# Five key projections of a decoder layer from fp32 to split fp32r, in an 8-core Trainium2 kernel

## What was changed

Key matrices 3 to 7 join the split ones: ScalarE and VectorE split them, and TensorE multiplies each 128x128 block in three fp32r products with 128 columns moving instead of one fp32 product. The splits are placed among the others in the orders of ScalarE and VectorE, and the raw slot of such a matrix is free once it is split. The 16 terms of the last layer's weight sums are issued two or three in each of groups 1 to 6, not in blocks of four ahead of the groups and in groups 1 and 2; their turning moves from groups 1 to 4 to groups 3, 4, 5 and 7; the first four bias additions move behind the splits of key 5.

```diff
-WSUM = 4
+EXTRA = {2: [("key", 6)], 3: [("value", 6)], 4: [("key", 7)]}
+SUMS = {1: 3, 2: 3, 3: 3, 4: 3, 5: 2, 6: 2}
+TURN_WEIGHTS = {3: 0, 4: 1, 5: 2, 7: 3}
...
-SPLITS = [m for m in range(NM) if MATRICES[m][0] == "out" or MATRICES[m][0] == "value" and 0 < MATRICES[m][1] < NG - 1]
+SPLIT_KEYS = range(3, NG)
+SPLITS = [m for m, (kind, g) in enumerate(MATRICES) if kind == "out" or kind == "value" and 0 < g < NG - 1 or kind == "key" and g in SPLIT_KEYS]
...
                 own_exps(6)
+                hi(("key", 3), 0)
+                hi(("key", 3), 1)
                 own_exps(7)
...
+                hi(("key", 4), 0)
+                hi(("key", 4), 1)
                 hi(("value", 4), 0)
+                values_out(3)
                 hi(("value", 4), 1)
-                values_out(3)
+                hi(("key", 5), 0)
                 rows_out(3)
-                hi(("value", 5), 0)
+                hi(("key", 5), 1)
                 values_out(4)
                 qT_out(0)
+                hi(("value", 5), 0)
                 hi(("value", 5), 1)
...
-                    if i == 3:
-                        hi(("value", 6), 0)
-                        hi(("value", 6), 1)
-                    hi(("out", i - 1), 0)
+                    for matrix in EXTRA.get(i, []):
+                        hi(matrix, 0)
+                    if i not in EXTRA:
+                        hi(("out", i - 1), 0)
                     qT_out(i)
-                    if i <= DC:
-                        weights_hi(i - 1)
+                    if i in TURN_WEIGHTS:
+                        weights_hi(TURN_WEIGHTS[i])
+                    for matrix in EXTRA.get(i, []):
+                        hi(matrix, 1)
+                        hi(("out", i - 1), 0)
                     hi(("out", i - 1), 1)
...
-                sum_weights(0)
-                sum_weights(1)
+                lo(("key", 5), 0)
+                lo(("key", 5), 1)
+                dve.wait_ge(s_madd, 1)
+                for i in range(POS):
+                    make_bias(i)
...
+                    sum_terms(SUMS.get(i, 0))
...
+                def project_split_turned(m, dst, rows_hi, rows_lo, heads):
+
+                    if heads[0] == 0:
+                        pe.wait_ge(s_lo, split_count(m, 1))
+                    for h in heads:
+                        for c in range(DC):
+                            weights_hi, weights_lo = (columns(t, m, c)[:, h * DH:(h + 1) * DH] for t in (split_hi, split_lo))
+                            nc.tensor.matmul(dst[:, h * P:(h + 1) * P], weights_hi, rows_hi[:, c, :], start=c == 0, stop=False)
+                            nc.tensor.matmul(dst[:, h * P:(h + 1) * P], weights_hi, rows_lo[:, c, :], start=False, stop=False)
+                            ins = nc.tensor.matmul(dst[:, h * P:(h + 1) * P], weights_lo, rows_hi[:, c, :], start=False, stop=c == DC - 1)
+                    return ins
...
-                    if kind == "key":
+                    if kind == "key" and m in PLACE:
+                        ins = project_split_turned(m, dst, cT_hi, cT_lo, quarters)
+                    elif kind == "key":
                         ins = project_turned(m, dst, ctx, quarters)
```

More of the change, by code:

```diff
@@ L132, in decoder_layer @@
         qT, bases = share([("qT", [P, NWIN, P], F32R)], [("bases", [P, NK, DC, D], I8)])
-        probsT, wsum = share([("probsT", [P, 2, REP * P], F32)], [("wsum", [P, WSUM, D], F32)])
+        probsT, wsum = share([("probsT", [P, 2, REP * P], F32)], [("wsum", [P, DC, D], F32)])
         probs, xprobs, xprobsT = share([("probs", [P, PROBS, REP, P], F32)], [("xprobs", [P, 2, GH, P], F32), ("xprobsT", [P, BANK], F32)])
@@ L478, in heads_lo, with sum_terms @@
                     nc.vector.tensor_tensor(head_lo[:, i % 2].rearrange(flat), headPS, head_hi[:, i % 2].rearrange(flat).bitcast(F32), ALU.subtract).then_inc(s_hlo, 1)
[L480 to L486, removed]
+                terms = iter([(o, k) for o in range(DC) for k in range(NK)])
+                def sum_terms(n):
+                    for o, k in islice(terms, n):
+                        if (o, k) == (0, 0):
+                            dve.wait_ge(s_ffn, 32)
                         if k == 0:
-                            nc.vector.tensor_scalar(wsum[:, o % WSUM, :], bases[:, k, o, :], alphas[:, k, o:o + 1], None, ALU.mult).then_inc(s_w, 1)
+                            nc.vector.tensor_scalar(wsum[:, o, :], bases[:, k, o, :], alphas[:, k, o:o + 1], None, ALU.mult).then_inc(s_w, 1)
                         else:
                             dve.wait_ge(s_w, NK * o + k)
-                            nc.vector.scalar_tensor_tensor(wsum[:, o % WSUM, :], bases[:, k, o, :], alphas[:, k, o:o + 1], wsum[:, o % WSUM, :], ALU.mult, ALU.add).then_inc(s_w, 1)
+                            nc.vector.scalar_tensor_tensor(wsum[:, o, :], bases[:, k, o, :], alphas[:, k, o:o + 1], wsum[:, o, :], ALU.mult, ALU.add).then_inc(s_w, 1)
                 def weights_lo(o):
@@ L559, in _ @@
                 own_max(7)
+                lo(("key", 3), 0)
                 own_probsT_out(6)
+                lo(("key", 3), 1)
                 dve.wait_ge(s_mask, 16)
@@ L565, in _ @@
                 lo(("value", 3), 0)
-                dve.wait_ge(s_madd, 1)
-                make_bias(0)
                 own_attn_out(1)
@@ L570, in _ @@
                 kT_out(3)
-                make_bias(1)
+                lo(("key", 4), 0)
+                lo(("key", 4), 1)
                 lo(("value", 4), 0)
-                make_bias(2)
-                lo(("value", 4), 1)
-                make_bias(3)
                 dve.wait_ge(s_used, NUMBER[("own_out", 0)] + 1)
@@ L591, in _ @@
                 nc.vector.tensor_tensor(x[:], x1[:], norm[:], ALU.add).then_inc(s_resid, 1)
+                lo(("value", 4), 1)
                 kT_out(4)
-                sum_weights(0)
-                sum_weights(1)
+                lo(("key", 5), 0)
[3 more added lines that the diff above has]
+                    make_bias(i)
                 lo(("value", 5), 0)
@@ L602, in _ @@
                         kT_out(5)
-                        sum_weights(2)
                     if i == 3:
@@ L611, in _ @@
                     normalise(i - 1)
[L612 to L615, removed]
+                    for matrix in EXTRA.get(i, []):
+                        lo(matrix, 0)
+                    if i not in EXTRA:
+                        lo(("out", i - 1), 0)
                     probsT_out(i - 1)
-                    if i <= DC:
-                        weights_lo(i - 1)
+                    if i in TURN_WEIGHTS:
+                        weights_lo(TURN_WEIGHTS[i])
+                    for matrix in EXTRA.get(i, []):
+                        lo(matrix, 1)
+                        lo(("out", i - 1), 0)
                     lo(("out", i - 1), 1)
@@ L621, in _ @@
                         make_bias(i)
-                    if i == 2:
-                        sum_weights(3)
                 bias_max(NG - 1)
@@ L838, in turn_weights @@
                         pe.wait_ge(s_wlo, o)
-                    turn(weightTurnPS, wsum[:, o % WSUM, :]).then_inc(s_wturn, 1)
+                    turn(weightTurnPS, wsum[:, o, :]).then_inc(s_wturn, 1)
                 pe.wait_ge(s_ones, 1)
@@ L887, in _ @@
                     turn_probs(i - 1)
-                    if i <= DC:
-                        turn_weights(i - 1)
+                    if i in TURN_WEIGHTS:
+                        turn_weights(TURN_WEIGHTS[i])
                     scores(i)
```

## The computation

```python
h_q = (rms(x) @ w_q.T).reshape(b, lq, 32, 128)      # w_q, w_k, w_v: 4096 x 512
h_k = (ctx @ w_k.T).reshape(b, lk, 32, 128)
h_v = (ctx @ w_v.T).reshape(b, lk, 32, 128)
score = softmax(where(mask, einsum('bqhd,bkhd->bhqk', h_q, h_k) + position_bias, -inf))
out = hidden + einsum('bhqk,bkhd->bqhd', score, h_v).reshape(b, lq, 4096) @ w_out.T
W_q = sum(alphas * bases, axis=0)                   # 4 x 512 x 512, int8 signs
y = x + layernorm(x) @ W_q.T
```

## Where the time went without the edit

| what | value |
|---|---|
| runs | 173.14 and 195.23 us (median 184.19) |
| profiled execution: time | 174.58 us |
| its span on the slowest core | 172.8 us (cores 167.1 to 172.8) |
| PE busy | 163.8 us, 95% |
| DVE busy | 114.0 us, 66% |
| ACT busy | 73.6 us, 43% |
| DVE lo half (L405), 28 of them | 1219 ns each |
| ACT hi half (L283), 28 of them | 1054 ns each |
| chain of waits | PE 81%, DMA 12%, SPq 3% |

### One profiled run, no edit

The page is one execution under the profiler, slowest core; times in us unless marked ns, Lnnn a source line. Parts: engine busy times, 40 slices in busy tenths (PEclk is TensorE's granted clock), DMA queues, the critical chain, the costliest instruction groups (busy, mean ns, idle before and its releaser), DMA issues.

```text
span 172.8 us, 2848 instructions; the slowest of 8 cores (167.1 to 172.8 us)
## 1 busy us (share of the span) xinstructions
PE 163.8 (95%) x1122; PEld 143.5 (83%) x1122; DVE 114.0 (66%) x184; ACT 73.6 (43%) x169; POOL 3.1 (2%) x9
## 2 busy tenths in 40 slices
PE   7865899999999999999999999999999999999993
PEld 7633379998999959899999899889999999975783
DVE  2107432873876597998985897962955777875672
ACT  2113044935544601153536609563373181828110
POOL 0100000000000003000000000000000000000010
PEclk9999789999999999999999999999999999999999
DMA  5799999999928999999898898799977974000001
GB/s 116 82 325 271 371 330 332 319 314 363 321 121 267 306 294 303 302 313 336 231 281 326 235 307 277 221 276 308 299 269 228 296 226 195 4 0 0 4 0 61
DMA packets 8365, 40.73 MB, mean 236 GB/s; under 512 B 1184, under 2 KB 1696, under 8 KB 4128
## 3 DMA queue, kind: packets, MB, share of 16 engines
q1 hardware_dynamic: 8352, 40.55, 75.6%
HBM read 40.28 MB, written 0.26 MB: 235 GB/s over the span
## 4 chain that ended last, share of the span: by engine, by line
PE 81%; DMA 12%; SPq 3%; issue 1%; DVE 1%; ACT 1%
PE psum L694 31%; PE psum L684 7%; DMA raw<-in_value 6%; PE psum L674 6%; PE psum L672 6%; PE psum L673 6%; DMA raw<-in_out 6%; PE psum L656 5%; PE psum L815 4%; PE psum L831 4%; PE psum L774 4%; SPq L224 2%; PE psum L722 2%; PE psum L753 1%; PE psum L751 1%
## 5 line engine op out<-in xcount | busy, mean ns | idle before, releaser
L405 DVE TENSOR_TENSOR split_lo<-raw,split_hi 128x1024 fp32r<-128x1024 f32 x28 | 33.9, 1219 | 5.4 <-ACT split_hi L283 5.3
L283 ACT ACTIVATE split_hi<-raw 128x1024 fp32r<-128x1024 f32 x28 | 29.2, 1054 | 7.6 <-DMA raw<-in_value 4.0
L694 PE MATMUL psum<-ctx,raw 128*128 128x128 f32 x256 | 30.9, 276 | 0.0
L694 PE MATMUL psum<-xT,raw 128*128 128x128 f32 x256 | 29.9, 275 | 0.0
L694 PEld LDWEIGHTS psum<-ctx,raw 128*128 128x128 f32 x256 | 29.7, 192 | 0.2
L694 PEld LDWEIGHTS psum<-xT,raw 128*128 128x128 f32 x256 | 29.4, 192 | 0.2
L312 ACT ACTIVATE xprobs<-xprobs,xnmax 128x128 f32<-128x128 f32 x32 | 12.5, 391 | 30.1 <-DVE xnmax L457 30.1
L294 ACT ACTIVATE probs<-psum,nmax 128x128 f32<-128x128 f32 x32 | 9.1, 370 | 11.0 <-DVE nmax L422 11.0
L672 PE MATMUL psum<-split_hi,head_hi 128*128 128x512 f32 x28 | 12.5, 446 | 0.0
L684 PE MATMUL psum<-raw,xT 128*128 128x512 f32 (+1 forms) x24 | 9.6, 530 | 2.3 <-DMA raw<-in_own_q 2.3
L684 PE MATMUL psum<-raw,ctx 128*128 128x512 f32 x16 | 9.0, 713 | 2.5 <-DMA raw<-in_value 2.5
(11 more groups left out here) (109 smaller groups left out, 245.2 us busy)
## 6 DMA issues: line engine op xcount, KB each, us to landing
raw<-in_key SPq DMA_DIRECT2D x8, 1024.0 KB, 14.0
raw<-in_query SPq DMA_DIRECT2D x8, 1024.0 KB, 8.4
raw<-in_out SPq DMA_DIRECT2D x8, 1024.0 KB, 9.5
raw<-in_value SPq DMA_DIRECT2D x7, 1024.0 KB, 11.8
pos<-in_pos SPq DMA_DIRECT2D x8, 256.0 KB, 11.8
raw<-in_own_q SPq DMA_DIRECT2D x4, 256.0 KB, 8.2
raw<-in_value SPq DMA_DIRECT2D x2, 512.0 KB, 11.5
raw<-in_own_out SPq DMA_DIRECT2D x1, 1024.0 KB, 15.8
```

What stands on the lines that cost most here:

```text
L283: nc.scalar.activation(half_of(split_hi, PLACE[m] % SPLIT, half), half_of(raw, m % RAW, half), ACT.Copy).then_inc(s_hi, 1)
L405: nc.vector.tensor_tensor(half_of(split_lo, PLACE[m] % SPLIT, half), half_of(raw, m % RAW, half), half_of(split_hi, PLACE[m] % SPLIT, half ...
L694: ins = nc.tensor.matmul(dst[:, h * P:(h + 1) * P], weights, rows[:, c, :], start=c == 0, stop=c == DC - 1)
```

## On the chip

Change in run time: +6.1%.

| | before | after |
|---|---|---|
| median of the runs | 173.35 us | 184.24 us |
| ratio of the undisturbed runs | | 1.0614, 95% interval 1.0578 to 1.0649 |
| profiled execution: time | 174.58 us | 183.94 us |
| its span, slowest core | 172.8 us | 181.9 us |
| PE busy | 163.8 us (95%), 1122 matmuls | 172.5 us (95%), 1202 matmuls |

The change makes the kernel 6.1% slower, 10.6 us of 173.3. The median of 184.19 us ahead of the prediction was that of two runs, one of them disturbed (195.23 us); with more runs the kernel before stands at 173.35 us.

What follows compares the result with a forecast made beforehand. TensorE was taken to bound the kernel from 55 us on. About 173 to 174.5 us, plus 8 for five key matrices, plus 1.5 for new waits, gave 183 us, range 174 to 196.

Steps and rivals of the forecast that it cites:

- TensorE's time goes straight to the end: From 55 us on TensorE is always busy, so its added or saved time between group 3's keys and the last group moves the end equally.
- The other half of the step: Freeing the raw slots of split key matrices earlier brings nothing while TensorE has no wait for data.
- The price of a product: In key matrices 3 to 7 the weight load sets the pace, 0.10 to 0.11 us, 7 to 9 us more for five.
- The two rivals: 128-column fp32r products stream as slowly as fp32, about 208 us, 15%; or loads hide behind streams, about 170.5 us.
- The step that failed: Three-slot split ring carries five more matrices, 1 to 2 us of new waits; spreading the weight sums makes room.
- the term of 1.5 us: The amount put into the sum for new waits, from an allowance of 1 to 2 us.
- The base of the sum: Time of the kernel before that the sum starts from, about 173 to 174.5 us.
- the 76% for slower by over 2%: Chance given to the whole kernel becoming slower by over 2%; within 2% had 0.14, faster by over 2% 0.1.

## Looking back

### Why the prediction came out as it did

**What happened, in short.** The kernel became 6.1% slower (184.24 us for 173.35) because TensorE was its limit and got 8.7 us more work: each of five key matrices takes 5.31 us as 48 fp32r products of 128 columns, each with its own load of a block of weights, where 16 fp32 products, with two loads and two records each in the trace, took 3.57 us. An fp32r product costs 0.111 us with 64 columns as with 128, and a record of the fp32 form cost as much, so 48 took the place of 32 at the same pace. With the fp32 products put back and the further splits and the order of the change kept, the kernel took 173.37 us. Another 1.3 us (0.73%, interval 0.2 to 1.3%) came from the new order of the last layer's weight sums and their turning, measured with that order alone. With the 8.7 us this makes 10.0 of the 10.6 us; the rest lies within the intervals.

**That TensorE's time goes straight to the end: right.** The forecast took the engine as the limit from 55 us on. The starts of the same work fell behind by 3.2 us after two keys and 9.2 us at the last out matrix, and hardly any of the delay was taken back on the way: between query 2 and key 6 it fell from 4.3 to 3.5 us, of which 0.44 us is a turning of a weight block that had moved to a later group. The other half of the step, that earlier free raw slots bring nothing, holds too: TensorE had no wait for data behind 20 us in either trace.

**The price of a product: the mechanism holds as far as the runs can tell, its size was at the upper end.** The forecast set the load's pace at 0.10 to 0.11 us, from products that moved only 18 columns, so 1.4 to 1.8 us more a matrix. It is 0.111 us and 1.74 us. Runs with 64 and 256 columns moved in the same products had paces of 0.111 and 0.119 us, so columns don't set it. With bf16 halves, whose load record is 99 ns long instead of 192, the pace was 0.056 us and the kernel took 172.55 us, so it isn't a fixed cost of a product either. Since that run made the moved rows bf16 too, the load itself isn't told apart from another cost of 4-byte operands. The Trainium skill, page "TensorE: Matmul & The Clock Gate", section "Weight-path perf modes — Fast Weight Load (FWL) and DoubleRow", says that the fast weight load takes full blocks of 128 columns and not fp32 ones; the traces agree, 99 ns for a bf16 block against 192 ns for an fp32 or fp32r one.

**The two rivals: neither came.** One had a 128-column fp32r product stream as slowly as an fp32 one, 0.22 us (about 208 us in all, given 15%); the other had the loads hide behind the streams, 0.058 us a product (about 170.5 us). In both the moved columns set the pace. A product with 64 columns took 0.111 us like one with 128, so in these products they don't.

**The step that failed: where the new waits come from.** The forecast allowed 1 to 2 us because a ring of three split slots would carry five more matrices, and took the spreading of the weight sums over the groups as making room, at no price. The runs showed the reverse. With no key split at all, but the weight sums, their turning and four bias additions in their new places, the kernel was already 0.73% slower (1.3 us, interval 0.2 to 1.3%), with two new waits for head_lo, the lo part of the weighed values, 0.9 us in all. With all ten further halves split on top it was 0.62% slower. The splits added 11 us of work to VectorE and cost nothing measurable. That the term of 1.5 us is near the 1.3 us is luck: it was put down to another cause.

The trace points to the turning of the weight blocks, and not to the terms of the sums. Two terms, 1.53 us, stand ahead of head_lo in group 6, but they end 0.05 us after the ScalarE result (head_hi) that it needs anyway. A turning in group 5 or 7 put VectorE's next work about 1 us later against TensorE (1.78 us behind the scores for 0.80 us), and TensorE waited 0.37 us and 0.51 us in the group behind. This part is read from the times, not tried alone. The forecast counted busy time, where the place in the order decided.

**The base of the sum: not reconciled with the table.** The sum began at 173 to 174.5 us, added 8 and 1.5, and came to 183 us: 184.24 us was measured. The base, and with it the 76% for slower by over 2%, rested on the profiled execution (174.58 us) and the faster of two runs (173.14 us), while the median given for the kernel before was 184.19 us. Against that median 183 us is 0.6% less and not 5% more, so the direction of the forecast hung on a choice of base that it did not state or justify. The choice was the right one: with more runs the kernel before stood at 173.35 us. The added time itself was short by about 1 us: 9.5 us forecast, 10.6 us measured.

### What to carry to other kernels

Splitting fp32 into three fp32r products pays only where each load is followed by enough columns. Here 512 columns cost 0.23 us a product, but 128 cost 0.111 and not a quarter of 0.23, so 48 products took 5.31 us against 3.57 us of the plain fp32 form. With 512 columns moving, a whole value matrix of the same size took 2.90 us in split form (112.19 to 115.09 us in the trace before) and at least 3.13 us in fp32 (153.57 to 156.70 us), so there the split is the shorter one for TensorE. Where the weights must be stationary and few rows move, count the loads (two for a block in fp32, three in split form), and look for products in the profile that move very few columns: here 18 columns took 0.10 us, close to the 0.111 us of 64 and of 128.

An idle engine isn't slack at every place of its order. Two terms of a sum, 1.53 us, put where VectorE waited for ScalarE anyway, showed no cost. The turning of a weight block, put into groups where TensorE had only one matrix to project ahead of the result, went with waits of 0.37 and 0.51 us in the next group. So look at what the engine would be doing at that place, and at how much the limiting engine has to do before it needs the result.

### What the runs showed of the hardware that had not been expected

With 64 columns moved instead of 128, at the same pace of 0.111 us and with TensorE busy 2.00 us of every 2.00, the granted clock fell from 2.4 to 1.2 GHz inside four of the five keys (for the first 1.00, 0.71, 0.50, 0.50 in successive windows of 2 us), and the kernel took 195.17 us instead of 184. This was one execution, but all eight cores show it, with mean clocks of 0.92 to 0.954. With 128 or 256 fp32r columns or 128 bf16 ones in the same places it stayed at 1.00 on the profiled core. So the busy column of a profile doesn't foretell the clock, and leaving out half of the moved data made the kernel slower. The Trainium skill, page "TensorE: Matmul & The Clock Gate", section "What's actually happening", calls the half rate the default that activity releases; in this run the half rate came back under an engine whose records show no gap.

At 1.2 GHz the pace of these products was 0.21 us for 0.111 us at 2.4 GHz, and that of fp32r products with 512 columns 0.43 us (76.35 to 76.78 us) for 0.23 us. Both slow with the clock by nearly the same factor.
